# Norms of q and k split into eight-column operations, a contiguous copy, and other orders of the steps, in a two-branch attention kernel

**Profile.** How to read it: one execution, slowest core, us unless ns; L and a number is a source line. 1 busy time by engine, 2 the same in 40 slices (tenths; PEclk the granted TensorE clock), 3 DMA queues, 4 the chain that set the end, 5 groups by cost and what they waited for, 6 DMA issues and landing times.

```text
span 1014.1 us, 24677 instructions
## 1 busy us (share of the span) xinstructions
PE 943.4 (93%) x9496; PEld 662.7 (65%) x9496; DVE 772.4 (76%) x2268; ACT 766.8 (76%) x2163; POOL 617.2 (61%) x479
## 2 busy tenths in 40 slices
PE   5999899999999999989899989999899999899996
PEld 3655677567766566757676557666676657576675
DVE  5387877987676887978764878796885788869876
ACT  4657687888666689799776578989886677698993
POOL 5237766885334676776631577587843465948861
PEclk9999999999999999999999999999999999999999
DMA  6001000000000000000000010000000001000000
GB/s 197 2 2 38 17 12 2 22 12 8 11 17 22 12 23 12 1 23 2 22 17 2 1 42 18 12 12 12 23 12 7 1 2 27 22 2 12 22 12 21
DMA packets 16374, 18.63 MB, mean 18 GB/s; under 512 B 4437, under 2 KB 11393, under 8 KB 16257
## 3 DMA queue, kind: packets, MB, share of 16 engines
q1 hardware_dynamic: 16257, 17.06, 6.4%
HBM read 6.56 MB, written 2.10 MB: 9 GB/s over the span
## 4 chain that ended last, share of the span: by engine, by line
PE 57%; ACT 26%; DVE 13%; issue 2%; POOL 0%; DMA 0%; SPq 0%; POOLq 0%; ACTq 0%; DVEq 0%
ACT ta L508 10%; PE ps L962 9%; PE ps L891 7%; PE ps L879 6%; PE ps L858 6%; PE ps L940 5%; PE ps L1094 5%; PE ps L1038 3%; PE ps L995 3%; PE ps L1107 3%; ACT ta L452 2%; DVE ta L713 2%; PE ps L1054 2%; DVE tb L716 2%; PE ps L1064 2%
## 5 line engine op out<-in xcount | busy, mean ns | idle before, releaser
L381 POOL TENSOR_TENSOR ta<-ta,tb 128x512 f32<-128x512 f32 x128 | 165.1, 1299 | 99.2 <-DVE tb L716 99.0
L962 PE MATMUL ps<-wqkv_s,xT 128*128 128x512 f32 x384 | 199.1, 615 | 9.5 <-DVE tb L716 5.5
L508 ACT ACTIVATE ta<-ps,nmax 128x128 f32<-128x128 f32 x512 | 182.8, 387 | 22.7 <-DVE nmax L742 21.8
L385 POOL TENSOR_TENSOR rn<-sm,halfpow 128x16 f32<-128x16 f32 x64 | 189.4, 2961 | 8.3 <-DVE sm L728 7.4
L392 POOL TENSOR_TENSOR ta<-ta,rsm 128x512 f32<-128x512 f32 x128 | 140.0, 1102 | 59.9 <-DVE rsm L747 59.7
L353 POOL TENSOR_TENSOR rstd<-arg,halfpow 128x2 f32<-128x2 f32 x80 | 58.0, 725 | 180.4 <-DVE arg L609 119.5
L508 ACT ACTIVATION_READ_ACCUMULATOR ta<-ps,nmax 128x1 f32 x512 | 115.9, 226 | 0.0
L742 DVE TENSOR_REDUCE nmax<-ps 128x4 f32<-128x512 f32 x128 | 84.6, 683 | 30.8 <-PE ps L995 30.2
L713 DVE TENSOR_TENSOR ta<-ps,tab 128x512 f32<-128x512 f32 x128 | 87.2, 682 | 25.5 <-ACT tc L485 25.0
L858 PE MATMUL ps<-ident,ta 128*128 128x128 f32 x672 | 98.9, 278 | 6.0 <-DVE ta L735 5.1
L858 PEld LDWEIGHTS ps<-ident,ta 128*128 128x128 f32 x672 | 76.7, 142 | 38.1 <-issue 16.6
(11 more groups left out here) (118 smaller groups left out, 1977.4 us busy)
## 6 DMA issues: line engine op xcount, KB each, us to landing
tb<-tb SPq DMA_DIRECT2D x64, 128.0 KB, 2.3
xin<-in_L_attn_x_dram SPq DMA_DIRECT2D x16, 128.0 KB, 2.2
out_dram<-x SPq DMA_DIRECT2D x16, 128.0 KB, 1.8
wqkv_s<-in_L_ffn_wqkv_dram SPq DMA_DIRECT2D x2, 768.0 KB, 7.6
w_raw<-in_L_ffn_w_dram SPq DMA_DIRECT2D x1, 682.0 KB
wo_s<-in_L_ffn_wo_dram SPq DMA_DIRECT2D x1, 512.0 KB, 10.0
wq_s<-in_L_attn_Wq_dram SPq DMA_DIRECT2D x1, 256.0 KB, 3.1
wout_s<-in_L_attn_Wout_dram SPq DMA_DIRECT2D x4, 64.0 KB
```

The source lines that it names most:

```text
L381: pool.tensor_tensor(t1[s][:, t, this], t1[s][:, t, this], t2[s][:, t, this], ALU.add).then_inc(qk_rot[s], 1)
L385: pool.tensor_tensor(rn[s][:, t, :], sm[s][:, t, :], halfpow[:, 0:2 * HEADS], ALU.pow).then_inc(rn_ready[s], 1)
L508: ins = act.activation(pb[s][:, t, e, c, :], BK[:, e, cols(c)], ACT.Exp, bias=nmax[s][:, t, e, c:c + 1], accum_out=psm[s][:, t, e, c:c + 1])
L962: return pe.matmul(BK[:, bank, :], shifted(t), wqkv_s[l][:, part * INNER:(part + 1) * INNER], start=True, stop=True)
```

**Starting point.**

| what | value |
|---|---|
| median of 3 runs | 1014.93 us |
| profiled execution: time / span | 1015.93 us / 1014.1 us |
| TensorE matmuls (PE) busy | 943.4 us, 93% |
| VectorE (DVE) busy | 772.4 us, 76% |
| ScalarE (ACT) busy | 766.8 us, 76% |
| GpSimd (POOL) busy | 617.2 us, 61% |
| floor L728, 128x16 from 128x32, 64 times | 186 ns each |
| copy of turned x L476, 64x256, 64 times | 401 ns each |
| x's loads (xin), median from issue to landing | 2.2 us |
| first transposes of z start | 9.01 us |
| granted clock of TensorE, mean | 0.995 |

**Computes.**

```python
x = x + layernorm(attn_ref(layernorm(x), ...))       # 8 heads of q, one k and v
x = x + layernorm(ffn_ref(layernorm(x), ...))        # the two layers below
def _layer(x, wqkv, qs, ksc, wo, lg, lb, w1, b1, w2, b2):
    h = shift_token(x)                               # second half of the channels moved by one token
    q, k, v = jnp.split(h @ wqkv, 3, axis=-1)        # 8 heads of 64
    q = l2norm(q) * qs                               # l2norm(t) = t / clip(norm(t), 1e-12)
    k = l2norm(k) * ksc
    q, k = rotary_xpos(q, k)
    o = local_attention(q, k, v)                     # windows of 64, each with the one before
    x = x + o @ wo
    h = layer_norm(shift_token(x)) * lg + lb
    a, g = jnp.split(h @ w1 + b1, 2, axis=-1)
    return x + (a * gelu(g)) @ w2 + b2
```

**Modification.** In the layers the floor and the power are done for q's eight columns and for k's eight columns, q's first. Before, the sums of q only counted as done, and one floor and one power of 16 columns followed those of k; the normed q now waits for q's power alone, the normed k for k's. The copy of turned x into xT (L476) walks the same elements in another order: it writes neighbouring elements one after the other and reads PSUM with a stride, where it read neighbours and wrote with a stride. In VectorE's program the statistics of the first x and its normed z come ahead of the scaling of the first weights. All five strings of TURNS are new; GpSimd's has 64 steps more.

```diff
@@ -200,8 +200,8 @@
         qkv_ps = Signal("qkv_in_psum", 3 + 3 * TILES * DEPTH)
         sq_ready = Signal("squares_ready", 3 + 2 * TILES * DEPTH)
         kv_sb = Signal("v_in_sbuf", 1 + TILES * DEPTH)
-        ss_ready = Signal("norms_squared_ready", TILES * (1 + DEPTH))
-        rn_ready = Signal("inverse_norms_ready", TILES * (1 + DEPTH))
+        ss_ready = Signal("norms_squared_ready", TILES * (1 + 2 * DEPTH))
+        rn_ready = Signal("inverse_norms_ready", TILES * (1 + 2 * DEPTH))
         qk_n = Signal("qk_normed", 3 + 2 * TILES * DEPTH)
         qkT_ps = Signal("qkT_in_psum", 3 + 2 * TILES * DEPTH)
         qkT_sb = Signal("qkT_in_sbuf", 3 + 2 * TILES * DEPTH)
@@ -380,10 +380,12 @@
                             this = slice(part * INNER, (part + 1) * INNER)
                             pool.tensor_tensor(t1[s][:, t, this], t1[s][:, t, this], t2[s][:, t, this],
                                                ALU.add).then_inc(qk_rot[s], 1)
-                        yield
-                        pool.wait_ge(ss_ready[s], ss_ready.at(k, TILES + j))
-                        pool.tensor_tensor(rn[s][:, t, :], sm[s][:, t, :], halfpow[:, 0:2 * HEADS],
-                                           ALU.pow).then_inc(rn_ready[s], 1)
+                        for part in range(2):
+                            yield
+                            here = slice(part * HEADS, (part + 1) * HEADS)
+                            pool.wait_ge(ss_ready[s], ss_ready.at(k, TILES + 2 * j + part))
+                            pool.tensor_tensor(rn[s][:, t, here], sm[s][:, t, here], halfpow[:, 0:HEADS],
+                                               ALU.pow).then_inc(rn_ready[s], 1)
                     for t in range(TILES):
                         for e in range(2):
                             yield
@@ -473,15 +475,15 @@
                     yield
                     act.wait_ge(xT_ps[s], xT_ps.at(k, 1 + 3 * l))
                     for e in range(2):
-                        ins = act.activation(xT[s][half(e), e:e + TOK].rearrange("p (n t) -> p t n", t=TILES),
-                                             BK[half(e), 1, 0:TOK].rearrange("p (t n) -> p t n", t=TILES), copy)
+                        ins = act.activation(xT[s][half(e), e:e + TOK].rearrange("p (n t) -> p n t", t=TILES),
+                                             BK[half(e), 1, 0:TOK].rearrange("p (t n) -> p n t", t=TILES), copy)
                     ins.then_inc(xT_sb[s], 1)
                     for t in range(TILES):
                         for part in range(2):
                             yield
                             act.wait_ge(qkv_ps[s], qkv_ps.at(k, qkv_at(l, t, part)))
                             if t and part == 0:
-                                act.wait_ge(ss_ready[s], ss_ready.at(k, TILES + l * TILES + t - 1))
+                                act.wait_ge(ss_ready[s], ss_ready.at(k, TILES + 2 * (l * TILES + t) - 1))
                             act.activation(sq[s][:, part * INNER:(part + 1) * INNER], BK[:, part, :],
                                            square).then_inc(sq_ready[s], 1)
                     for t in range(TILES):
@@ -628,14 +630,14 @@
 
                 def attention_block():
 
+                    if k == 0:
+                        yield
+                        opening_stats(0)
+                        yield
+                        opening_normed(0)
                     if k == 0 and s == 0:
                         yield
                         scale_first_projections()
-                    if k == 0:
-                        yield
-                        opening_stats(0)
-                        yield
-                        opening_normed(0)
 
                     for t in range(TILES):
                         yield
@@ -720,18 +722,14 @@
                         here = slice(part * HEADS, (part + 1) * HEADS)
                         sums = dve.tensor_reduce(ss[s][:, t, here, 0],
                                                  by_head(sq[s][:, part * INNER:(part + 1) * INNER]), AX_X, ALU.add)
-                        if part == 0:
-                            sums.then_inc(own[s], 1)
-                            links[s] += 1
-                            return
                         link(sums)
-                        dve.tensor_reduce(sm[s][:, t, :], ss[s][:, t, :, :], AX_X, ALU.max).then_inc(ss_ready[s], 1)
+                        dve.tensor_reduce(sm[s][:, t, here], ss[s][:, t, here, :], AX_X,
+                                          ALU.max).then_inc(ss_ready[s], 1)
 
                     def normed_qk(t, part):
                         this = slice(part * INNER, (part + 1) * INNER)
                         dve.wait_ge(qk_rot[s], qk_rot.at(k, part_at(l, t, part)))
-                        if part == 0:
-                            dve.wait_ge(rn_ready[s], rn_ready.at(k, TILES + l * TILES + t))
+                        dve.wait_ge(rn_ready[s], rn_ready.at(k, TILES + 2 * (l * TILES + t) + part))
                         dve.tensor_tensor(
                             by_head(qk[s][:, t, this]), by_head(t1[s][:, t, this]),
                             rn[s][:, t, part * HEADS:(part + 1) * HEADS].unsqueeze(2).broadcast_to([P, HEADS, DH]),
@@ -1122,57 +1120,58 @@
 TURNS = {
     "sync": (
-        "121002331020331002113223103220123100123301230121302302132013"
+        "021023131023200132031213021300321011322301232011033201231203"
     ),
     "gpsimd": (
-        "0123001122330000000110101012112100212221233231103333322122030300332003111111202022001212113333303121"
...
+        "0123001122330000000001101001112112110022122223132213013333333213222033023000030111111012210020012221"
...
     "vector": (
-        "0001213200301012112233320301100000102000020010000131001000012112103121110211201103212223112123113203"
...
+        "0001213230001012112232303011003000201000201000000110010300021211130121110211200113221223121123113123"
...
     "tensor": (
-        "0021012102003013101320103202101012101020100332130120103020320311002002111200312022311313001121232002"
...
+        "0010211320200301101301022031021012101020100332130201031020320110020021312012013022310131311212320023"
...
```

More of the change, by code:

```diff
@@ L629, in attention_block @@
                 def attention_block():
-                    if k == 0 and s == 0:
-                        yield
-                        scale_first_projections()
                     if k == 0:
@@ L638, in attention_block @@
                         opening_normed(0)
+                    if k == 0 and s == 0:
+                        yield
+                        scale_first_projections()
                     for t in range(TILES):
@@ L1124 @@
     "sync": (
-        "121002331020331002113223103220123100123301230121302302132013"
+        "021023131023200132031213021300321011322301232011033201231203"
     ),
     "gpsimd": (
-        "0123001122330000000110101012112100212221233231103333322122030300332003111111202022001212113333303121"
-        "2022330330021231132232330000000110010120120112222212131311032323232333130303200010111320210200112221"
-        "1130302231321203030313232311323220303300101010110010122100221222110132322333232313033033200100311011"
@@ L1131 @@
-        "1002022112112332302232321303133032201011332223030300000110110110102120121231123202233331332223203030"
-        "320001111131002020222211232310133323210333321323"
+        "0123001122330000000001101001112112110022122223132213013333333213222033023000030111111012210020012221"
+        "2210331333333210122233033001223113223233000000001100101021021110222222112132131103332233233233133203"
+        "0000011113100202021101202211101230332333322113202030133232113232230033001010010100110011221010212222"
@@ L1133 @@
+        "2112102332233332323133303033200110011310101100002122121221232332302220331333132203300111332220303300"
+        "0000101011110011121200212123121320222333333132232230033320000001111113100202202222121231310133233332"
+        "210333233123"
     ),
     "scalar": (
-        "0001021121020023001313001230101112302010102201011223130210133020330032020030220001012120013013103310"
-        "0311200212100311202110111131322132213102132122302330320331332222022102022313203333130303332132200110"
-        "2333110020012210011001211100020301001201111322332111133122212332233022222331323021322100321330303303"
@@ L1138 @@
[L1138 to L1147, removed]
+        "0001012113202200001300113301012211200101023201010221123310233010330020200022300010212013010103333110"
@@ new lines @@
+        "1120302120131120201120011113321132213101322122303023320313322202320201232231023333133003323300212110"
+        "3213130020021120011001121100200300011201131123321213111321223233223022332123322023120213012330330033"
+        "0333130000011002101011311002233231201202203033213221222231102110302310102302032230023100003121030103"
+        "0001003313122210032021132111202112111111221322113302120322322232033032233323023313303330313311003202"
```

(37 more changed lines are left out.)

**Outcome.** The edit saved 1.2% of the run time.

The changed kernel takes 1002.57 us (median of 4 runs, 1002.05 to 1002.90) against 1015.09 us for the kernel before beside it: ratio 0.9875, 95% interval 0.9862 to 0.9887. That is 12.5 us faster, where 3.2 were forecast.

The account below looks back on a forecast made before the run. TensorE was taken to bound the kernel, busy for 943.4 of 1014.1 us. From 1014.9 us, 2.7 for the opening and 0.5 for the new orders were subtracted, giving about 1011.7 us, range 1005 to 1018.

Parts of the forecast that it names:

- the new orders: The engines' new step orders could win or lose a few us of TensorE's 60 us idle; 0.5 us gain taken.
- What bounds the kernel: TensorE bounds it, busy 943.4 of 1014.1 us; moving other engines' work matters only where TensorE runs dry, mostly the opening.
- The opening: Kernel start: first x's statistics and z fit under the weights' wait, so the first projection starts 2.5 to 3 us sooner.
- The price of the split: Halved powers add 20 us to GpSimd, 64 more floors some 14 us to VectorE; neither on the chain that ends last.
- The split's return: In the layers, q's inverse norms come over 1 us sooner, but not on the chain that ends last; no gain counted.
- The way to the other side: Added work and worse orders delay TensorE 0.1 us in 64 tiles, opening's gain absorbed: about 1020 us; slower given 0.19.
- The copy: Copy of turned x to contiguous xT: should stay near 400 ns.

Follow-up runs that it names:

- the opening alone: The kernel before with only the first x's statistics and z moved ahead of scaling the first weights: 1012.8 us against 1015.03, ratio 0.9976.

**Why the prediction was wrong.**

**The main cause.** That the kernel would be faster was forecast, but only 2.2 of the 12.5 us came for the reason given. The rest of the gain is that of new orders which take q's inverse norms early, together with a split that delivers them early. With the normed q made to wait for k's power, and nothing else changed, 8.4 of the 12.5 us were gone by the ratios (1010.68 us against 1002.57). Neither half gains alone: the split alone in the old orders took 1022.58 us against 1015.03, all operations of the change in the old orders 1020.14, and the new orders with one power of 16 columns 1025.83. From all operations in the old orders to the same in the new ones it is 17.5 us, of which some 2.5 go with a lower granted clock of TensorE in the runs of the slower one.

**What bounds the kernel: right, but not where it can gain.** TensorE stayed the engine with the most work, and its time outside busy fell from 70.7 to 61.3 us of the span. The other 3.9 us of the 13.3 us between the spans show as shorter busy time for the same 9496 matmuls, whose ends are modelled. But the prediction held that TensorE runs dry mostly in the opening. Only 2.7 of the 9.4 us that its time outside busy fell lie in the first 16 us; the other 6.7 lie behind them. It also counted all of the 11.5 us before the first projection as idle, where TensorE transposes for 0.7 of them.

**The opening: right.** 2.5 to 3 us were forecast. The first projection came 2.66 us sooner (8.83 us, was 11.49), and the opening alone took 1012.8 us against 1015.03: 2.2 us kept, about as forecast (2.7). The first transposes started at 6.35 us (forecast 6.1, before 9.01).

**The price of the split: right in size, wrong in where it lies.** Eight columns took 1694 ns in the mean and 1642 in the median (1640 forecast). GpSimd's powers in the layers took 25.9 us more, and GpSimd 23.4 us more in all (20 forecast); VectorE's floors took 12 us more with their waits (14 forecast). But the prediction said that neither lies on the chain that ends last. With the split alone in the old orders VectorE's share of that chain rose from 13 to 19%, and the kernel lost 7.5 us. In the changed kernel GpSimd's share rose from 0 to 3%.

**The split's return: the step that failed.** The prediction set the earlier q norms at nothing, since no wait for them was on the old chain, and the new orders at 0.5 us, as if they were drawn apart from the split. Both readings of the old trace were true: VectorE had 0.0 us of idle time before a normed q or k. But that zero was made by the old order, which placed the normed q well behind its power. Worked out by pairing each tile's instructions in the traces: before, the normed q of a sequence's first tile started 3.2 us after its power's end in the median, and 1.1 us in the tightest of 32 (of the second tiles one of 32 stood at 0.3 us). With the new orders and one power of 16 columns the median is 3.0 us, but in five of the 32 it is under 0.4 us, down to 0.1: those tiles were placed earlier than such a power can serve them. With the split it is 5.3 us, and one of 32 is under 0.4 us. The changed kernel shows the use directly: seven of its 64 normed q, of first and second tiles, start before k's power of the same tile has ended, by up to 2.2 us, which a power for both could not have allowed. So a wait of zero said that the operation was hidden, not what the kernel could do if it came sooner: an order that uses it was the other half of the change.

**The way to the other side** (added work and less fitting orders make TensorE wait for normed q and k, 0.1 us in each of 64 tiles, and the opening's gain is lost, about 1020 us; summed, 1021.3). The times in the old orders lie near it, 1020.14 us for all operations and 1022.58 for the split alone, but by luck: TensorE's matmuls behind the readers of inverse norms waited 6.1 us with the split alone, 5.3 before. The wait that it named came where the new orders met one power of 16 columns: 11.8 us, against 5.1 in the changed kernel.

**The copy.** Forecast at about 400 ns as before, it took 380 ns; with the old copy in the changed kernel the time was 1003.89 us against 1002.57, 1.4 us by the ratios, with intervals that overlap.

**What to carry to other kernels.**

Where engines run several streams in fixed orders, an operation with no wait behind it may still be limiting, if the order was laid around its length. Ask not only who waits for it now, but how far its users could move forward if it came sooner, and price a new order and a new latency together, never as a sum of two parts; here the split alone made the kernel 7.5 us slower, the new orders without it 10.8 us slower (the opening's gain included), and the whole made it 12.5 us faster. The other way round, a part of such a change that looks free (a floor of 170 ns, a power on an engine at 61%) is not free in an order that was laid without it; which of the two cost more was not measured.

**What the runs showed of the hardware.**

VectorE's normed q and k reads two tensors from SBUF, and it can stand still for GpSimd with no wait in the profile: the time is inside its record. Over all 128 in the changed kernel the median is 684 ns, the mean 760 and the longest 3987. Laid beside GpSimd's instructions: 38 of the 128 started while GpSimd ran nothing, and none of them took over 693 ns; of the 18 that started beside a GpSimd operation of 512 columns (the sum of the rotary products L381, the division of the probabilities L394) 15 took over 720 ns; of the 72 that started beside a power, one did (737 ns). The rotary products, which read one tensor from PSUM and one from SBUF, never took over 694 ns in 256.

Fourteen of these 16 ended 0.55 us after the GpSimd operation that ran at their start, also where GpSimd went on at once with its next one. So VectorE was held for the rest of one operation. One was held longer. From the changed kernel's timeline of VectorE and of GpSimd (start, us, engine, line):

```profile
446.64 3.99 DVE L733 TENSOR_TENSOR ta<-ta,rn 128x512 f32<-128x512 f32 x1
...
450.55 0.68 DVE L740 TENSOR_REDUCE nmax<-ps 128x4 f32<-128x512 f32 x1
```

```profile
444.57 1.04 POOL L394 TENSOR_TENSOR ta<-ta,rsm 128x512 f32<-128x512 f32 x1
445.57 2.51 POOL L381 TENSOR_TENSOR ta<-ta,tb 128x512 f32<-128x512 f32 x2
448.04 2.03 POOL L394 TENSOR_TENSOR ta<-ta,rsm 128x512 f32<-128x512 f32 x2
```

VectorE's instruction started during the first of the two L381 and ended 0.55 us after the second of the last two L394, so it sat through four GpSimd operations in a row. Why this one was not let in after the first stays open.

In the new orders with one power of 16 columns 33 of the 128 took over 720 ns, 32 of them beside L381 or the division; the mean rose from 760 to 836 ns, 9.7 us over the 128, which VectorE has more to do there. The Trainium skill, SBUF — State Buffer, section "Who interferes with whom", says that a VectorE instruction with two SBUF inputs contends with a GpSimd instruction that reads SBUF. The trace agrees for the operations of 512 columns; beside the powers, which read SBUF too, it shows next to none. For VectorE instructions in a 2-port perf mode the same section says that whoever issues first gets the shared pair of ports for the whole instruction. The 14 instructions here, of another kind, fit that; the one of 3.99 us does not.

Powers cost by column: 2961 ns for 16 (before), 1694 for 8, 1809 for 9 and 710 for 2 (changed kernel, means). Halving one costs 427 ns more in all, and brings the first half 1.27 us sooner.
